# Batches outside and head pairs inside in an attention loop, with table loads, a store and a wait moved

**Profiler page.** How to read it: one execution, slowest core, us unless ns; L and a number is a source line. 1 busy time by engine, 2 the same in 40 slices (tenths; PEclk the granted TensorE clock), 3 DMA queues, 4 the chain that set the end, 5 groups by cost and what they waited for, 6 DMA issues and landing times.

```text
span 509.1 us, 7802 instructions
## 1 busy us (share of the span) xinstructions
PE 417.9 (82%) x2562; PEld 284.1 (56%) x2566; DVE 341.2 (67%) x854; ACT 249.0 (49%) x653; POOL 152.2 (30%) x246
## 2 busy tenths in 40 slices
PE   5788843139999970589989999999999998889984
PEld 2476533113444430466767777777777776666742
DVE  3999996314544521737766888888888885558875
ACT  4456611102322230026845666666666666568774
POOL 6946520320000003654332333333333331101100
PEclk9999965559999996599999999999999999999989
DMA  7982759520111112440000000000000000000001
GB/s 216 329 216 80 265 193 364 200 93 22 42 41 43 33 42 83 146 153 2 0 1 2 0 2 1 2 0 1 1 1 1 1 1 1 2 0 1 22 22 41
DMA packets 33607, 33.96 MB, mean 67 GB/s; under 512 B 10784, under 2 KB 28448, under 8 KB 33312
## 3 DMA queue, kind: packets, MB, share of 16 engines
q1 hardware_dynamic: 32800, 31.37, 19.5%
q0 software_dynamic: 768, 2.10, 1.3%
HBM read 28.22 MB, written 5.24 MB: 66 GB/s over the span
## 4 chain that ended last, share of the span: by engine, by line
PE 65%; DVE 19%; POOL 4%; issue 4%; ACT 3%; DMA 2%; SPq 2%; DVEq 0%; ACTq 0%; POOLq 0%
PE psum L1184 16%; PE psum L1120 12%; PE psum L1207 7%; PE psum L1196 6%; PE psum L1217 6%; DVE big L661 5%; PE psum L1229 5%; PE psum L1255 5%; DVE m L654 5%; PE psum L1323 2%; SPq L302 2%; POOL big L388 2%; DVE big L833 1%; POOL moe_in L381 1%; PE psum L1142 1%
## 5 line engine op out<-in xcount | busy, mean ns | idle before, releaser
L1184 PE MATMUL psum<-lnT,a_all 128*128 128x256 f32 x384 | 93.9, 395 | 3.5 <-DVE big L833 2.8
L833 DVE TENSOR_TENSOR big<-psum,big 128x768 f32<-128x768 f32 x64 | 58.3, 952 | 42.4 <-PE psum L1184 38.3
L1184 PEld LDWEIGHTS psum<-lnT,a_all 128*128 128x128 f32 x384 | 72.0, 194 | 24.4 <-issue 12.7
L398 POOL TENSOR_TENSOR big<-big 64x512 f32<-64x512 f32 x32 | 40.5, 1264 | 126.4 <-DVE big L833 126.4
L538 ACT ACTIVATE ln_sb<-psum,nmax 128x256 f32<-128x256 f32 x128 | 60.2, 481 | 17.4 <-DVE nmax L841 17.4
L850 DVE TENSOR_SCALAR ln_sb<-ln_sb,rsum 128x256 f32<-128x256 f32 x128 | 62.3, 546 | 1.1
L550 ACT COPY big<-psum 128x512 f32<-128x512 f32 x64 | 34.5, 589 | 47.8 <-PE psum L1217 47.8
L841 DVE TENSOR_REDUCE nmax<-psum 128x2 f32<-128x512 f32 x64 | 41.2, 686 | 11.2 <-PE psum L1207 10.9
L1120 PE MATMUL psum<-big,lnT 128*64 x96 | 45.6, 619 | 0.0
L399 POOL TENSOR_TENSOR big<-big 64x512 f32<-64x512 f32 x32 | 40.6, 1269 | 1.9
L1207 PE MATMUL psum<-kvrT,big 64*128 64x256 f32 x256 | 37.2, 410 | 0.5 <-ACT big L529 0.5
(11 more groups left out here) (191 smaller groups left out, 786.6 us busy)
## 6 DMA issues: line engine op xcount, KB each, us to landing
big<-in_L_ffn_gate_w_dram SPq DMA_DIRECT2D x1, 4096.0 KB, 15.2
big<-in_L_ffn_up_w_dram SPq DMA_DIRECT2D x1, 4096.0 KB, 14.3
big<-in_L_ffn_down_w_dram SPq DMA_DIRECT2D x2, 2048.0 KB, 8.6
big<-in_L_xattn_Wq_dram SPq DMA_DIRECT2D x1, 2048.0 KB, 11.7
big<-in_L_xattn_Wo_dram SPq DMA_DIRECT2D x1, 2048.0 KB, 10.7
big<-in_L_xattn_w_kc_q_dram SPq DMA_DIRECT2D x1, 1536.0 KB, 16.4
moe_in<-zero SPq DMA_DIRECT2D x1, 1536.0 KB, 6.7
ln_sb<-moe_in SPq DMA_DIRECT2D x12, 128.0 KB, 2.1
```

The costliest lines, as they stand in the source:

```text
L833: ins = dve.tensor_tensor(prod[:, s % 2, at, :], q, tab.rearrange("p (j n) -> p j n", j=3), ALU.mult)
L1184: mm = pe.matmul(ps[j // 2][:, (j % 2) * N:(j % 2 + 1) * N], a_all[:, p, c, at:at + P], lnT[:, c, b * N:(b + 1) * N], start=(c == 0), stop ...
```

**Timings so far.**

| | before |
|---|---|
| Time, median of three | 512.48 us |
| Profiled execution, its own time | 510.91 us |
| Its span in the trace | 509.1 us |
| Busy: TensorE matmul, VectorE, ScalarE, GpSimd | 417.9, 341.2, 249.0, 152.2 us |
| Share of the chain that ended last: PE, DVE, POOL, ACT, SPq | 65%, 19%, 4%, 3%, 2% |
| Idle of TensorE just before the output projection (L1255), of it behind ScalarE's context copies | 2.3, 1.5 us |
| Queries of one step in the steady attention, in the chain | 2.79 us, every 6.60 us |

**Reference program.**

```python
x = x + _L0_xattn_ref(ctx_512, _layernorm(x), ...)
x = x + _L0_ffn_ref(_layernorm(x), router_w, gate_w, up_w, down_w)   # top-1 of 8 experts
x = x + _L1_xattn_ref(_layernorm(x), ctx_512, Wq, w_kc_q, w_kc_kv, W_qr, W_kr, Wo)
x = x + _L1_ffn_ref(_layernorm(x), w_gate, w_up, w_down)             # quantized weights

# _L1_xattn_ref
q_hk  = (hidden_q @ Wq.T).reshape(Bv, Sv, H, K)
q_big = jnp.einsum('bshk,hkq->bshq', q_hk, w_kc_q)
q_big = _apply_rope(q_big, sin_q, cos_q)            # the rotation tables
kv_r  = _apply_rope(kv_c, sin_k, cos_k)
q_r   = jnp.einsum('bshq,hqr->bhsr', q_big, W_qr)
k_r   = jnp.einsum('bld,hdr->bhlr', kv_r, W_kr)
attn  = jax.nn.softmax(jnp.einsum('bhsr,bhlr->bhsl', q_r, k_r), axis=-1)
ctx   = jnp.einsum('bhsl,bld->bhsd', attn, kv_r)    # then w_kc_kv and Wo

# _L1_ffn_ref: scale of a weight
scale = jnp.mean(jnp.abs(w)) + EPS
wq = jnp.clip(jnp.round(w / scale), -1.0, 1.0)
```

**Change tried.** The steps count pairs inside and batches outside. The rotation tables get a tile of their own and are loaded by eight transfers (sixteen before) ahead of the scatter instead of ahead of the last slot's store. GpSimd computes each inverse deviation one batch sooner between its gathers, and VectorE normalizes each batch right after its addition; the first rotation product stands ahead of the last two normalizations. The weights of the last block are loaded after the fourth gather instead of the eighth. TensorE waits for all four transposed batches after the small queries of step 0, for the scales at step 6 instead of step 5, and the first two output projections stand whole in the last two steps.

```diff
+        rope_sb = sb("rope_sb", [P, 2, 3, N])
...
         def pair(s):
-            return s // B
+            return s % PAIRS
         def batch(s):
-            return s % B
+            return s // PAIRS
...
+            rope_v = rope_q.rearrange("k p (j n) -> p k j n", j=3)
+            for chunk, row, j, at, count in ((0, 0, 0, 32, 64), (0, 64, 0, 0, 32), (0, 96, 1, 0, 32),
+                                             (1, 0, 0, 0, 32), (1, 32, 1, 0, 32), (1, 64, 0, 32, 64),
+                                             (2, 0, 1, 32, 64), (2, 64, 1, 32, 64)):
+                sp.dma_start(rope_sb[row:row + count, :, chunk, :], rope_v[at:at + count, :, j, :]).then_inc(S["rope_q_in"], 16)
             sp.wait_ge(S["scat_out"], 16 * T)
...
-            sp.wait_ge(S["up_ps"], SLOTS)
-            for k, tab in enumerate((cosq, sinq)):
-                for chunk, row, j, src, count in (...):
-                    sp.dma_start(tab[row:row + count, chunk * N:(chunk + 1) * N], ...).then_inc(S["rope_q_in"], 16)
             slot_out(SLOTS - 1, (SLOTS - 1) % 2)
-            sp.wait_ge(S[f"yg_in{T - 1}"], 16)
+            sp.wait_ge(S["yg_in3"], 16)
             for w, (src, o) in enumerate(((fg, FI // P), (fu, FI // P), (fd, C))):
...
-            for b in range(B + 2):
+            for b in range(B + 1):
                 if b < B:
                     for t in (2 * b, 2 * b + 1):
                         pool.indirect_dma_start(out=yg[:, t, :], ...)
-                if b >= 2:
-                    pool.wait_ge(S["stat2_ok"], b - 1)
-                    inv_std(2 * b - 4, 2).then_inc(S["rstd2_ok"], 1)
+                if b >= 1:
+                    pool.wait_ge(S["stat2_ok"], b)
+                    inv_std(2 * b - 2, 2).then_inc(S["rstd2_ok"], 1)
+            pool.wait_ge(S["rstd2_ok"], B)
...
             def pair_context_T(s):
                 act.wait_ge(S["ctxT2_ps"], s + 1)
+                if s == 0:
+                    act.wait_ge(S["x2_ok"], T)
...
             add_experts(0)
+            normalize_batch(0)
             add_experts(1)
-            normalize_batch(0)
+            normalize_batch(1)
             add_experts(2)
-            normalize_batch(1)
+            dve.wait_ge(S["rope_q_in"], 16 * 8)
+            rope_products(0)
+            normalize_batch(2)
             add_experts(3)
-            normalize_batch(2)
             normalize_batch(3)
-            dve.wait_ge(S["rope_q_in"], 16 * 16)
-            for s in range(3):
-                rope_products(s)
+            rope_products(1)
+            rope_products(2)
...
             queries(0)
             batch_T(1)
-            pe.wait_ge(S["ln2T_ok"], 2)
             queries(1)
             batch_T(2)
             batch_T(3)
-            pe.wait_ge(S["ln2T_ok"], B)
             queries(2)
             small_queries(0)
+            pe.wait_ge(S["ln2T_ok"], B)
...
                 if s + 1 < STEPS:
                     small_queries(s + 1)
+                if s == FIRST_CHUNK:
+                    pe.wait_ge(S["fscale_ok"], 1)
                 if s >= 2:
                     contexts(s - 2)
...
                     pe.matmul(ps[3][:, N:N + 3], ones[:, :], fsum[:, :], start=True, stop=True).then_inc(S["ftot_ps"], 1)
-                    pe.wait_ge(S["fscale_ok"], 1)
-                if s == STEPS - 3:
-                    out_projection(0, range(PAIRS // 2))
-                if s == STEPS - 2:
-                    pe.wait_ge(S["ctxT2_ok"], STEPS - B + 1)
-                    out_projection(0, range(PAIRS // 2, PAIRS))
-                if s == STEPS - 1:
-                    out_projection(1, range(PAIRS))
+                if STEPS - 2 <= s < STEPS:
+                    out_projection(s - (STEPS - 2), range(PAIRS))
```

More of the change, by code:

```diff
@@ L78, in program @@
         ctxT_all = big[:, 0:8192].rearrange("p (a n) -> p a n", a=PAIRS)
-        cosq = big[:, 8192:8960]
-        sinq = big[:, 8960:9728]
         prod = big[:, 16384:20992].rearrange("p (b u n) -> p b u n", b=2, u=9)
@@ L831, in rope_products @@
                 q = psum[:, 0:2, :].rearrange("p a n -> p (a n)")[:, 0:3 * N].rearrange("p (j n) -> p j n", j=3)
-                for at, tab in ((slice(0, 9, 4), cosq), (slice(5, 8), sinq)):
-                    ins = dve.tensor_tensor(prod[:, s % 2, at, :], q, tab.rearrange("p (j n) -> p j n", j=3), ALU.mult)
+                for k, at in enumerate((slice(0, 9, 4), slice(5, 8))):
+                    ins = dve.tensor_tensor(prod[:, s % 2, at, :], q, rope_sb[:, k], ALU.mult)
                 ins.then_inc(S["rope_mul"], 1)
```

**Forecast.** The prediction took waits before the attention and at its step 5 as recoverable, with attention steps bound by TensorE at 6.60 us each. Terms 6.6 + 4.2 + 0.5 + 1 - 1 = 11.3 us gave 501.2 us, range 496.5 to 505.5.

**After the run.** New time over old: 0.9839, so faster.

The changed kernel takes 504.44 us (median of four runs, 503.25 to 505.0) against 512.58 us before: 8.1 us less, ratio 0.9839 with a 95% interval of 0.9816 to 0.9863. That is inside the forecast range of 496.5 to 505.5 and 3.2 us above the forecast 501.2. The profiled execution took 504.97 us, its span is 503.5 us. The work is the same: TensorE is busy for 419.4 us (417.9 before), VectorE for 343.8 (341.2), ScalarE for 248.9 (249.0), GpSimd for 152.5 (152.2). What changes is waiting.

What follows compares the result with a forecast made beforehand.

Steps and rivals of the forecast that it cites:

- the last store of the experts: Between last expert and attention: store no longer waits behind sixteen table loads, goes near 188.9, about 6.6 us earlier.
- the loads in their new place: Table loads moved ahead of the scatter, where DMA engines are 20 to 50% busy: nothing counted for them.
- TensorE's wait, at attention step 5, for the scales: Attention step 5: scales awaited one step later give back 2.4 + 0.86 + 0.95 = 4.2 us in wait, transposes and scores.
- the term for the new order of the work between experts and attention: Before the attention: batch-first order starts first queries about 1.8 us earlier, of which 0.5 us is kept as gain.
- the weight load among the gathers: Last four gathers: weight loads share the engines with them, which can cost 1 to 2 us; 1 us taken off.
- the output projection: End of the kernel: the output projection's wait, 2.3 us idle, mostly goes, a gain of 1 us.
- The rival: Last four gathers held by the 3 MB weight load's whole 15 us, VectorE behind them: near 515 us; slower 0.03.

**Why the time came within the range though the hand-over and the end did not hold.**

The main cause of the gain is the last store of the experts. Before the change it waited in the issuing queue behind sixteen table loads, 9.56 us of issuing. With the tables loaded early and the store put at once, and nothing else, the kernel took 504.9 us against 512.6: 7.6 us less, where the forecast had 6.6. The interval of the 7.6 us is 5.0 to 9.9, so the term holds: everything up to the attention hung on this one store. The forecast counted nothing for the loads in their new place, and no cost shows: the copy of the last expert's result began between 188.2 and 189.8 us in the six kernels with early loads, and at 188.5 and 189.0 us in the two without. The reason given, DMA engines that are 20 to 50% busy, is the average over longer slices; in the two stretches from 92 to 96 and 96 to 100 us, where most of these loads now run, they were 96 and 79% busy before the change.

The second cause is TensorE's wait, at attention step 5, for the scales of the last block's weights. With that wait moved one step later and nothing else, the kernel took 508.3 us, 4.3 us less, where the forecast had 4.2: a stall of 2.4 us, and 1.8 us in the transposes and scores behind it, which ran at a lower clock. The windows view (stretch, length, busy time of PE, PEld, DVE, ACT and POOL, granted clock, DMA share, GB/s) shows that clock, first in the kernel before, where the stall ended at 265.26, then over the same steps after the change:

```profile
260.00:264.00 4.00, 2.97 (x16) 2.57 (x14) 2.82 (x6) 1.51 (x7) 0.77 (x1) 1.00 0.00 0
264.00:268.00 4.00, 2.74 (x14) 2.25 (x16) 1.13 (x4) 1.17 (x2) 2.52 (x2) 0.69 0.00 0
```

```profile
257.00:261.00 4.00, 4.00 (x27) 3.32 (x22) 2.80 (x5) 2.01 (x9) 1.15 (x1) 1.00 0.00 0
261.00:265.00 4.00, 4.00 (x31) 2.56 (x30) 3.90 (x10) 2.65 (x10) 2.53 (x2) 1.00 0.00 0
```

Both edits together, and nothing else, gave 501.5 us, 11.1 us less.

The step that failed is the term for the new order of the work between experts and attention. The forecast kept 0.5 us of gain for it and took off 1 us for the weight load among the gathers. The hand-over runs from the first gather to the transposes with which the attention begins its steady 6.6 us a step. It took 41.3 us with the change against 37.9 before: 3.4 us lost instead of 0.5. It began as forecast, with the first queries 1.7 us earlier relative to the gathers (1.8 in the forecast). Of the loss that followed two parts are measured, and a third is left over:

- VectorE was held up beside GpSimd. GpSimd went on to its first rotation sums as soon as its own last inverse deviation was done, the same one that released VectorE's last two normalizations, and these took 2.78 us beside the sums, where the pair takes 0.73. With the sums held until the normalizations were done, the pair took 0.73 us, the hand-over 39.6 us and the kernel 501.4 us: 1.7 us of the loss by the hand-over (part of the kernel's shorter time lies elsewhere in it). The forecast has no term for the sums: it did not look at what GpSimd does beside VectorE.
- The weight load slowed the gathers: the sixth took 7.03 us in the chain of waits, the second 2.75. With the weights loaded after the last gather the first rotation came 2.3 us earlier, but the hand-over was shorter by only 0.8 us, since the third queries then took 4.34 instead of 2.86 us, at a granted clock of 0.53. The 1 us that the forecast took off for the load, an estimate without a row behind it, was near that.
- The rest is 3.4 - 1.7 - 0.8 = 0.9 us, if the two parts add; the two edits were not run together, no run isolates the rest, and its cause stays open. The in-order work of VectorE between the first and second rotation, an addition and two normalizations, is one candidate, but not the only one. With the sums held, VectorE was done with it at 214.19 and then waited 0.38 us for TensorE's second queries, which took 4.54 us after 4.32 us of idling, where they take 2.86 at full clock.

The order of the steps is not the loss: with pairs inside as in the change, but the old order of the hand-over and the old time of the weight load, the kernel took 502.0 us and the hand-over 37.9, as with store and scales alone (501.5 and 38.0).

The forecast's other miss is 1 us for the output projection, whose wait of 1.5 us on ScalarE's copies was to go. It went, and TensorE waited 1.70 us a little earlier for VectorE's softmax instead. First that wait in the timeline of TensorE in the changed kernel, then the scores of the last two steps in the chains of waits, before and after:

```profile
417.78 1.09 PE L1221 MATMUL psum<-ident,ln_sb 128*128 128x128 f32 x8 [1.70 <-DVE ln_sb L853]
```

```profile
425.54 1.09 PE psum L1207 x8
...
432.85 1.06 PE psum L1207 x8
```

```profile
418.87 1.06 PE psum L1211 x8
...
426.33 1.06 PE psum L1211 x8
```

No queries are left to run in the last steps, so a step there is as long as the softmax chain, and in the kernel before projection matmuls had filled that place. The scores of the last step begin 6.5 us earlier (432.85 before, 426.33 after) where those of the step before were 6.7 us earlier (425.54 and 418.87): nothing was gained. So the measured sum is 11.1 from store and scales, less 3.4 in the hand-over, and 0 at the end: 7.7 us, against 8.1 measured and 11.3 forecast. The forecast was too high by 2.9 us in the hand-over and by 1 us at the end; that the time still lies in the range is owed to the range's width.

The rival, a time near 515 us with all four gathers held for the weight load's whole 15 us, did not come: the load kept the DMA engines busy for about 12 us (199 to 211), not 15, and the sixth gather landed in 7.03 us while they were.

Two statements of the Trainium skill bear on this. The Trainium skill's page "SBUF — State Buffer", section "Who interferes with whom", says that a VectorE instruction such as this normalization can need a port pair that it shares with GpSimd, and that the one which comes second then waits for the whole instruction of the other. The trace agrees that VectorE was held beside GpSimd: the sums took 1.26 and 1.27 us, as everywhere, the longest normalization 1.45 where the median is 0.41, and the pair ended at 217.07, just behind the second sum (216.91). That the later one waits it does not show: the first normalization begins in the record at 214.29, the first sum at 214.33. The Trainium skill's page "DMA: Bandwidth & Descriptors", section "Issuing engines are not separate DMA queues", says that transfers issued by different engines run on the same 16 DMA engines and interleave. The trace agrees: a gather issued by GpSimd took 7.03 us instead of 2.75 beside a load issued by SyncE's queue, and with that load after the last gather the eight gathers landed in 2.7 us at the median.

**What to carry to other kernels.**

Look in the issuing queue for what stands ahead of a transfer that everything waits for: sixteen small loads held one store for 6.6 us, and loading them earlier was the greater part of the gain. When two engines are released by one semaphore, see what both do next; if one of them is off the critical path, hold it until the other is done. An order that starts the first step earlier is worth what the second and third steps keep of it, so follow the in-order engine to the point where the loop runs steadily.

**What was not expected of the hardware.**

Two normalizations of 128x256 on VectorE, 0.73 us as a pair, took 2.78 us beside GpSimd's sums, in the changed kernel and again (2.77 us) with the weights loaded late.

TensorE lost its clock in short gaps. At attention step 5 of the kernel before it idled 2.29 us, and over the 4 us that hold the end of that gap the granted clock was 0.69. In the changed kernel the second queries came after 3.95 us of idling and took 5.38 us, where the same matmuls take 2.86 at full clock; the granted clock had been 1.00 from 206.5 to 209 us, before it fell. This is TensorE's timeline, and then the windows view of the same kernel:

```profile
210.82 5.38 PE L1188 MATMUL psum<-lnT,a_all 128*128 128x256 f32 x12 [3.95 <-DVE big L836]
```

```profile
209.00:216.00 7.00, 5.18 (x12) 4.10 (x13) 5.83 (x13) 0.00 (x0) 3.48 (x6) 0.51 0.24 92
216.00:222.00 6.00, 4.45 (x25) 3.27 (x25) 2.79 (x3) 1.17 (x2) 3.43 (x3) 1.00 0.00 0
494.00:501.00 7.00, 4.09 (x24) 2.56 (x24) 2.54 (x7) 2.21 (x2) 0.00 (x0) 0.63 0.11 37
```

The granted clock was 0.51 there, the lower of the two levels (1.2 GHz), and 1.00 in the stretch behind. The last line is the end of the kernel: a clock of 0.63, and the last eight matmuls took 1.88 us where they took 1.05 in the kernel before. They took 1.88 too with the scales alone moved, with store and scales moved, and with the old hand-over, and 1.05 with the store alone moved, with the weights loaded late, and with the sums held. So the runs do not tie this fall of the clock to any one edit; each of these is one profiled execution, and why it falls stays open.
